# Norm blocks of both layers: statistics taken batch by batch in the loop, and gate product and transpose back as one product

**Trace summary.** How to read it: one execution, slowest core, us unless ns; L and a number is a source line. 1 busy time by engine, 2 the same in 40 slices (tenths; PEclk the granted TensorE clock), 3 DMA queues, 4 the chain that set the end, 5 groups by cost and what they waited for, 6 DMA issues and landing times. The chain is left out here.

```text
span 3713.6 us, 76513 instructions
## 1 busy us (share of the span) xinstructions
PE 3164.8 (85%) x23839; PEld 2511.1 (68%) x23840; DVE 2612.8 (70%) x7259; ACT 2022.7 (54%) x4933; POOL 1414.4 (38%) x1776
## 2 busy tenths in 40 slices
PE   5999999999999963999981688888888889548998
PEld 3777777677777753699970477777777777547777
DVE  4898888989888856733336678877877877552444
ACT  3666666666666622155540567667666667213443
POOL 1111111111111111277761566666666667214430
PEclk9999999999999965999995899999999989657999
DMA  3000000000000002011113000000000000011111
GB/s 84 1 1 0 0 0 0 0 0 0 0 0 0 1 12 93 14 47 47 46 53 89 1 2 2 1 2 2 1 2 2 1 2 2 29 69 32 39 38 29
DMA packets 75265, 69.39 MB, mean 19 GB/s; under 512 B 17681, under 2 KB 66961, under 8 KB 74401
## 3 DMA queue, kind: packets, MB, share of 16 engines
q1 hardware_dynamic: 53744, 35.79, 3.3%
q0 software_dynamic: 12832, 26.31, 2.6%
q10 hardware_dynamic: 8448, 4.20, 0.4%
HBM read 44.76 MB, written 21.50 MB: 18 GB/s over the span
## 5 line engine op out<-in xcount | busy, mean ns | idle before, releaser
L529 ACT ACTIVATE PN<-duo,nmax 128x512 f32<-128x512 f32 (+3 forms) x1024 | 526.5, 526 | 370.7 <-DVE nmax L415 366.5
L1574 DVE TENSOR_SCALAR PT<-duo 128x384 int32<-128x384 int32 (+1 forms) x768 | 413.5, 593 | 224.8 <-PE duo L1763 217.9
L498 POOL TENSOR_TENSOR RB<-rec,one 128x256 f32<-128x256 f32 x256 | 156.7, 612 | 1089.3 <-DVE rec L423 1089.3
L415 DVE CUSTOM_DVE_ANT_0 duo<-duo,maskW 128x512 f32<-128x512 f32 (+3 forms) x1024 | 470.2, 520 | 32.9 <-PE duo L594 32.7
L1651 ACT ACTIVATE PT<-PT 128x384 f32<-128x384 f32 (+1 forms) x768 | 374.3, 558 | 152.3 <-DVE PT L1574 152.3
L593 PE MATMUL duo<-KH,QS 128*128 128x256 f32 (+2 forms) x1024 | 372.1, 374 | 5.1 <-ACT PN L529 1.7
L614 PE MATMUL duo<-ident,PN 128*128 128x128 f32 x2560 | 360.7, 279 | 12.8 <-DVE PT L436 11.6
L614 PEld LDWEIGHTS duo<-ident,PN 128*128 128x128 f32 x2560 | 277.9, 141 | 92.5 <-DVE PT L436 55.6
L627 PE MATMUL duo<-PT,V 128*64 128x512 f32 (+3 forms) x2048 | 332.0, 445 | 0.2
L436 DVE COPY PT<-duo 128x512 f32<-128x512 f32 x384 | 261.1, 680 | 88.5 <-PE duo L614 83.2
L1472 POOL TENSOR_TENSOR PT<-PT,Dg 128x256 f32<-128x256 f32 x256 | 196.5, 768 | 326.9 <-ACT PT L1651 322.1
(11 more groups left out here) (375 smaller groups left out, 7942.5 us busy)
## 6 DMA issues: line engine op xcount, KB each, us to landing
rows<-hn_h SPq DMA_DIRECT2D x32, 256.0 KB, 2.3
W<-in_w SPq DMA_DIRECT2D x3, 1792.0 KB, 13.0
X<-in_x SPq DMA_DIRECT2D x16, 256.0 KB, 5.5
yg<-ffn SPq DMA_DIRECT2D x16, 256.0 KB, 3.7
yg<-ffn ACTq DMA_DIRECT2D x16, 256.0 KB, 4.1
Y<-in_w SPq DMA_DIRECT2D x2, 2048.0 KB, 10.0
out<-X SPq DMA_DIRECT2D x16, 256.0 KB, 2.3
hg<-rows,idx POOLq DMA_INDIRECT x136, 2.6
```

Of the source, the lines that this page charges most:

```text
L415: ins = nc.vector.tensor_tensor_reduce(out=tile, in0=tile, in1=maskW[:, (NT - 1 - i) * P:S], scale=-1.0, scalar=-MASKED, op0=ALU.add, op1= ...
L529: ins = act.activation(PN[:, h % 4, pc:pc + (i + 1) * P], bank[(3 * h + k) % SRING][:, c:c + (i + 1) * P], ACT.Exp, bias=nmax[:, h % 2, i: ...
L1574: nc.vector.tensor_scalar(PT[:, h % PRING, c:c + w].bitcast(I32), bank[(3 * h + k) % SRING][:, m:m + w].bitcast(I32), 0x7FFFFFFF, None, AL ...
```

**Old kernel.**

| what | value |
|---|---|
| time, median of 3 runs | 3715.48 us (3710.27 to 3718.64) |
| the profiled execution: time, span | 3715.29 us, 3713.6 us |
| busy, whole span | PE 3164.8 us (85%), DVE 2612.8 (70%), ACT 2022.7 (54%), POOL 1414.4 (38%) |
| layer 0: first statistics to the last eviction of rows | 1343.62 to 1426.92 us |
| granted clock, 1343.0 to 1371.5 and 1371.5 to 1430.0 | 0.50 and 0.50 |
| busy in 1371.5 to 1430.0 (58.5 us) | PE 53.53 us, PEld 52.60, DVE 23.31, ACT 21.99, POOL 0.17 |
| layer 1: normed rows begin, last eviction of rows ends | 3209.51 us, 3264.92 us |
| busy in 3209.5 to 3266.0 (56.5 us) | PE 53.52 us, PEld 52.60, DVE 23.31, ACT 22.00, POOL 0.00 |

**Task.**

```python
def _layernorm(x, axis=-1, eps=1e-05):
    m = jnp.mean(x, axis=axis, keepdims=True)
    v = jnp.var(x, axis=axis, keepdims=True)
    return (x - m) / jnp.sqrt(v + eps)
...
    # x: (16, 512, 128) float32, the input after the seeds are drawn
    h = _layernorm(x, axis=-1) * (1 + ca) + sa
    x = x + ga * _L0_attn_ref(h, L0_attn_K, L0_attn_V, L0_attn_WQ, L0_attn_WK, L0_attn_WV, L0_attn_WO)
    h = _layernorm(x, axis=-1) * (1 + cb) + sb
    x = x + gb * _L0_ffn_ref(h, L0_ffn_gate_w, L0_ffn_w1, L0_ffn_w2, L0_ffn_w3)
...
    h = _layernorm(x, axis=-1) * (1 + ca) + sa
    x = x + ga * _L1_attn_ref(h, L1_attn_W)
    h = _layernorm(x, axis=-1) * (1 + cb) + sb
    x = x + gb * _L1_ffn_ref(h, L1_ffn_router_w, L1_ffn_w1, L1_ffn_b1, L1_ffn_w2, L1_ffn_b2)
...
# _L0_ffn_ref begins with the scores of 8 experts for every token
        x = hidden_states.reshape(-1, Hd)
        scores = x @ gate_w.T
...
# _L1_ffn_ref likewise
        scores = jax.nn.softmax(jnp.einsum('bsd,ed->bse', x, router_w), axis=-1)
```

**Change tried.** The statistics, their aggregation and the power are taken batch by batch inside the loop, with two buffers. VectorE takes the sums of batch b + 1 ahead of the norming of batch b, and the moments of batch b + 1 behind it, and GpSimd's power has 4 values per partition, 16 times. GpSimd copies the identity beside the gate's 8 columns (IG, 136 columns). Instead of a gate product and a transpose per tile, TensorE multiplies hT2 with IG, so that rows and scores lie side by side in one PSUM tile. ScalarE evicts both (128x544), and VectorE copies the scores from there to SC. The last two batches are unrolled, as the first two were before.

```diff
@@ -728,37 +728,39 @@
 
         def hidden_rows(tag, gate_in, rows, SC):
 
-            s_in, s_st, s_var, s_rstd, s_norm, s_xt, s_h, s_sc, s_bk, s_hn, s_ev = (
-                sem(f"{tag}_{n}") for n in ("in", "st", "var", "rstd", "norm", "xt", "h", "sc", "bk", "hn", "ev"))
+            s_in, s_ig, s_st, s_ag, s_var, s_rstd, s_norm, s_xt, s_h, s_bk, s_hn, s_ev = (
+                sem(f"{tag}_{n}") for n in ("in", "ig", "st", "ag", "var", "rstd", "norm", "xt", "h", "bk", "hn", "ev"))
             s_out = [sem(f"{tag}_out{n}") for n in range(2)]
-            ALL = B * NT
+            W = P + E
             with ExitStack() as mem:
-                gateT = sb(mem, f"gate_{tag}", [P, E])
-                bnA = sb(mem, f"bn_{tag}", [P, ALL, 6])
-                mvA = sb(mem, f"mv_{tag}", [P, ALL, 2])
-                rsA = sb(mem, f"rstd_{tag}", [P, ALL])
+                IG = sb(mem, f"ig_{tag}", [P, W])
+                bn2 = sb(mem, f"bn_{tag}", [P, 2, NT, 6])
+                mv2 = sb(mem, f"mv_{tag}", [P, 2, NT, 2])
+                rs2 = sb(mem, f"rstd_{tag}", [P, 2, NT])
                 mod2 = sb(mem, f"mod_{tag}", [P, 2, 2])
                 xn2 = sb(mem, f"xn_{tag}", [P, 2, NT, D])
                 hT2 = sb(mem, f"hT_{tag}", [P, 2, S])
-                hn2 = sb(mem, f"hn_{tag}", [P, 2, NT, D])
-
-                def run(eng, step, tail):
+                hn2 = sb(mem, f"hn_{tag}", [P, 2, NT, W])
+
+                def run(eng, step, tail=lambda eng: None):
 
                     for b in range(2):
-                        step(eng, b, b, True)
-                    with eng.Fori(1, B // 2) as k:
+                        step(eng, b, b, True, False)
+                    with eng.Fori(1, B // 2 - 1) as k:
                         for par in range(2):
-                            step(eng, 2 * k + par, par, False)
+                            step(eng, 2 * k + par, par, False, False)
+                    for par in range(2):
+                        step(eng, B - 2 + par, par, False, par == 1)
                     tail(eng)
 
                 with nc.Block() as block:
                     @block.sync
                     def _(sp):
-                        sp.dma_start(gateT[:, :], gate_in).then_inc(s_in, 16)
-
-                        def step(sp, b, par, first):
+                        sp.dma_start(IG[:, P:W], gate_in).then_inc(s_in, 16)
+
+                        def step(sp, b, par, first, final):
                             sp.wait_ge(s_hn, b + 1)
-                            sp.dma_start(rows[bass.ds(b * S, S), :].rearrange("(i p) d -> p i d", p=P), hn2[:, par, :, :])\
+                            sp.dma_start(rows[bass.ds(b * S, S), :].rearrange("(i p) d -> p i d", p=P), hn2[:, par, :, 0:P])\
                                 .then_inc(s_out[par], 16)
 
                         def tail(sp):
@@ -769,40 +771,57 @@
 
                     @block.gpsimd
                     def _(pool):
-                        pool.wait_ge(s_var, 1)
-                        pool.tensor_tensor(rsA[:, :], mvA[:, :, 1], half[:, 0:1].broadcast_to([P, ALL]), ALU.pow).then_inc(s_rstd, 1)
+                        pool.tensor_copy(IG[:, 0:P], ident[:, :]).then_inc(s_ig, 1)
+
+                        def step(pool, b, par, first, final):
+                            pool.wait_ge(s_var, b + 1)
+                            pool.tensor_tensor(rs2[:, par, :], mv2[:, par, :, 1], half[:, :], ALU.pow).then_inc(s_rstd, 1)
+
+                        run(pool, step)
 
                     @block.vector
                     def _(dve):
                         def row(n):
                             return X[:, bass.ds(n, 1), :].rearrange("p o d -> p (o d)")
 
-                        for n in range(ALL):
-                            nc.vector.bn_stats(bnA[:, n, :], X[:, n, :])
-                        nc.vector.tensor_copy(mod2[:, 0, :], modT[:, 2:4, 0]).then_inc(s_st, 1)
-                        dve.wait_ge(s_st, 1)
-                        for n in range(ALL):
-                            nc.vector.bn_aggr(mvA[:, n, :], bnA[:, n, :])
-                        nc.vector.tensor_copy(mod2[:, 0, :], modT[:, 2:4, 0]).then_inc(s_st, 1)
-                        dve.wait_ge(s_st, 2)
-                        nc.vector.tensor_scalar(mvA[:, :, 1], mvA[:, :, 1], LN_EPS, None, ALU.add).then_inc(s_var, 1)
-                        dve.wait_ge(s_rstd, 1)
-
-                        def scores_out(b, par):
-                            dve.wait_ge(s_sc, b + 1)
-                            nc.vector.tensor_copy(SC[:, bass.ds(b * NT, NT), :],
-                                                  bank[2 + par][:, 0:NT * E].rearrange("p (i e) -> p i e", i=NT)).then_inc(s_ev, 1)
-
-                        def step(dve, b, par, first):
+                        def sums(b, par):
+                            for i in range(NT):
+                                last = nc.vector.bn_stats(bn2[:, par, i, :], row(b * NT + i))
+                            last.then_inc(s_st, 1)
+
+                        def moments(b, par, first):
+                            dve.wait_ge(s_st, b + 1)
                             if not first:
                                 dve.wait_ge(s_h, b - 1)
                             nc.vector.tensor_copy(mod2[:, par, :], modT[:, 2:4, bass.ds(b, 1)].rearrange("p k o -> p (k o)"))
                             for i in range(NT):
-                                n = b * NT + i
-                                last = nc.vector.tensor_scalar(
-                                    xn2[:, par, i, :], row(n), mvA[:, bass.ds(n, 1), 0], rsA[:, bass.ds(n, 1)],
-                                    ALU.subtract, ALU.mult)
+                                last = nc.vector.bn_aggr(mv2[:, par, i, :], bn2[:, par, i, :])
+                            last.then_inc(s_ag, 1)
+                            dve.wait_ge(s_ag, b + 1)
+                            nc.vector.tensor_scalar(mv2[:, par, :, 1], mv2[:, par, :, 1], LN_EPS, None, ALU.add).then_inc(s_var, 1)
+
+                        def rows_in(b, par, first):
+                            dve.wait_ge(s_rstd, b + 1)
+                            if not first:
+                                dve.wait_ge(s_xt, b - 1)
+                            for i in range(NT):
+                                last = nc.vector.tensor_scalar(xn2[:, par, i, :], row(b * NT + i), mv2[:, par, i, 0:1],
+                                                               rs2[:, par, i:i + 1], ALU.subtract, ALU.mult)
                             last.then_inc(s_norm, 1)
+
+                        def scores_out(b, par):
+                            dve.wait_ge(s_hn, b + 1)
+                            nc.vector.tensor_copy(SC[:, bass.ds(b * NT, NT), :], hn2[:, par, :, P:W]).then_inc(s_ev, 1)
+
+                        sums(0, 0)
+                        moments(0, 0, True)
+
+                        def step(dve, b, par, first, final):
+                            if not final:
+                                sums(b + 1, 1 - par)
+                            rows_in(b, par, first)
+                            if not final:
+                                moments(b + 1, 1 - par, first and b == 0)
                             if not first:
                                 scores_out(b - 2, par)
 
@@ -818,9 +837,11 @@
                             act.wait_ge(s_bk, b + 1)
                             if not first:
                                 act.wait_ge(s_out[par], 8 * (b - par))
-                            act.activation(hn2[:, par, :, :].rearrange("p i d -> p (i d)"), bank[4 + par], ACT.Copy).then_inc(s_hn, 1)
-
-                        def step(act, b, par, first):
+                                act.wait_ge(s_ev, b - 1)
+                            act.activation(hn2[:, par, :, :].rearrange("p (g j) d -> p g j d", g=2),
+                                           duo[1 + par][:, :, 0:2 * W].rearrange("p g (j d) -> p g j d", j=2), ACT.Copy).then_inc(s_hn, 1)
+
+                        def step(act, b, par, first, final):
                             act.wait_ge(s_xt, b + 1)
                             if not first:
                                 act.wait_ge(s_bk, b - 1)
@@ -836,19 +857,13 @@
                         def back(b, par, first):
                             pe.wait_ge(s_h, b + 1)
                             if not first:
-                                pe.wait_ge(s_ev, b - 1)
-                            for i in range(NT):
-                                last = nc.tensor.matmul(bank[2 + par][:, i * E:(i + 1) * E], hT2[:, par, i * P:(i + 1) * P],
-                                                        gateT[:, :], start=True, stop=True)
-                            last.then_inc(s_sc, 1)
-                            if not first:
                                 pe.wait_ge(s_hn, b - 1)
                             for i in range(NT):
-                                cols = slice(i * P, (i + 1) * P)
```

(7 more changed lines are left out.)

**Outcome.** The edit saved 1.6% of the run time.

| | before | after |
|---|---|---|
| time, median of 4 runs | 3714.52 us (3710.27 to 3718.64) | 3655.15 us (3650.46 to 3656.80) |
| ratio, 95% interval | | 0.9838 (0.9821 to 0.9855) |
| span of the profiled execution | 3713.6 us | 3655.1 us |

The kernel is 59.4 us faster. From the first statistics to the start of the next block, the norm block of layer 0 took 86.2 us before (1343.6 to 1429.8) and 53.5 us after (1344.6 to 1398.1). That of layer 1 took 86.3 us (3181.6 to 3267.9) and 54.1 us (3155.3 to 3209.4). So both together are 64.9 us shorter, while the span is 58.5 us shorter. The other 6.4 us went to parts whose code did not change. The attention of layer 1, measured from its first VectorE subtraction into QG to its last, took 1039.9 us before and 1043.3 us after, and the experts of layer 0 took 1.2 us more. The first statistics also began 1.0 us later.

The account below looks back on a forecast made before the run. VectorE was to limit the new norm loop at about 3.1 us per batch. Nearly 25 us ahead of it plus 3 in it, 28 per block less one, made 54 for two: 3715.5 - 54 = 3661.5, rounded to 3662 us (3648 to 3679).

Parts of the forecast that it names:

- nearly 25 us per block: Ahead of the loop in each norm block: 27.8 us serial part falls to some 3 us for one batch.
- 3.1 us per batch: In the norm loop: VectorE's work near 2.9 us plus a short stall, instead of 3.30 us per batch.
- 3 us saved per block: In the norm loop: 16 batches, each 0.2 us shorter, give 3 us per block.
- one for start and end: At each norm block's start and end: 1 us taken off the summed gain of 28 us per block.
- VectorE takes over: In the norm loop: VectorE replaces TensorE as the limit, at about 3.1 us per batch.
- 2.9 us of its own work: VectorE per batch: statistics 0.78, norming 1.14, aggregation 0.27, and some 0.7 us for epsilon, two small copies and handovers.
- a short stall for the power: VectorE in the loop: a short wait per batch, since only the next statistics cover GpSimd's 1.0 us power.
- The rival that would have made it slower: Norm loop: serial VectorE-GpSimd handovers, 5.2 us per batch, 30 us lost per block, about 3726 us; slower by over 0.2%: 0.03.
- The 2.7 us per batch: TensorE in the loop: four transposes and eight 136-column passes, at 0.22 us per 128-column transpose, instead of 3.30 us.
- whatever TensorE's clock does: In the norm loop: VectorE's limit of about 3.1 us per batch holds at any TensorE clock.
- passed on to the end: Both norm blocks run alone between neighbours, so their whole gain, 54 us for two, reaches the kernel's end.

**Why the prediction was right in direction and size, and which terms were not.**

The prediction was 3662 us (3648 to 3679), and the kernel takes 3655.15 us, against 3714.52 us before.

**The main cause: the serial part ahead of the loop is gone.** Before, VectorE took all 64 statistics (12.47 us) and aggregations (4.32 us), and GpSimd the 64 powers (10.52 us), while TensorE and ScalarE stood still. The first norming began 27.88 us after the first statistics, and now it begins 2.69 us after them. That is 25.2 us in each of the two blocks, 50.4 of the 64.9 us that the two blocks got shorter. With this part of the change alone, the gate product and the transpose kept apart, the two blocks were 47.7 us shorter and the kernel took 3675.15 us against 3716.21 us. The prediction said "nearly 25 us per block" for this, and this step held.

**The loop gave more than was said.** The prediction had 3.1 us per batch and 3 us saved per block, less one for start and end. Measured from the first norming to the end of the last eviction, layer 0 took 55.4 us before and 48.0 us after, so 7.4 us less. The term of the batch was mis-sized: it takes 2.90 us from norming to norming where 3.1 was predicted, so 16 times 0.41, or 6.6 us, instead of 3. The other 0.8 us is the end, which was booked as a loss of 1. Most of this shows behind the last norming: from there to the end of the last eviction it took 10.05 us before, since TensorE lagged behind the normings, and 4.5 us after. With the statistics alone in the loop the same stretch from first norming to last eviction took 56.9 us, so this gain comes with the merged product.

**What limits the new loop was half right.** The prediction said that VectorE takes over, with 2.9 us of its own work and a short stall for the power. The loop has two limits that take turns, since one pass of it has two batches. In layer 0 one batch takes 2.80 us and is closed by a round: VectorE norms (1.03 us), aggregates and adds the epsilon, GpSimd takes its power (1.01 us), and VectorE norms the next batch 0.03 us after it. The statistics fit behind that power. The next batch takes 3.00 us and is closed by VectorE's own work, with the power over 0.24 us before; 0.33 us of it is a pause at the start of a pass, for which the profile shows no wait. The last two batches stand outside the loop, have no pause and take 2.80 us each. With the statistics of 14 of the 16 batches left out, they took 2.80 us as well, and in the loop VectorE waited 1.1 us for GpSimd in every batch. That loop took 2.97 us per batch, since its norming began 0.15 to 0.24 us after the power. With the powers of 14 of the 16 batches left out instead, the batches took 2.58 and 2.91 us. So VectorE's own work was 2.75 us in the mean, not 2.9, and the number came out near although the predicted limit sets only every other batch.

**The rival that would have made it slower did not come.** It had a batch of 5.2 us, with VectorE and GpSimd strictly in series and the power slowed by VectorE's traffic. The power took 1.01 us in the loop (1006 to 1052 ns over 32 of them), just as in the attention blocks before, and the statistics ran beside it.

**The merged product is worth about half here of what it is worth alone.** Alone, with the statistics still ahead of the loop, it brought a batch to 2.29 us and the kernel to 3678.08 us against 3716.21 us; the two blocks were 33.2 us shorter. On top of the statistics in the loop it takes the kernel from 3675.15 to 3655.15 us, and the two blocks are 17.3 us shorter by it. There the batch is 2.90 us, set by VectorE and GpSimd, so the rest of the gain has nowhere to go: 47.7 us for the statistics alone and 33.2 us for the product alone make 80.9, and both together gave 64.9 us. The 2.7 us per batch that the prediction gave TensorE at the low clock was near: the four transposes took 0.71 and the product 1.91 us.

**The clock.** The prediction said that VectorE sets the pace "whatever TensorE's clock does", and that held as far as three steps show. The clock rose from 0.50 to 1.00 at 1356.4 us, in the loop. The normings of batches 0 to 3 were at 1347.33, 1350.13, 1353.13 and 1355.99 us, 2.89 us apart at the low clock, and they were 2.90 us apart at the full one. So the full clock shortens mainly the end. The last two products took 2.13 us of weight loads and the last transposes 0.42, where one product took 1.91 and the transposes 0.71 us at the low clock. From that, about 2 us per block is an estimate of what it gave (2 x 1.91 - 2.13, and 0.71 - 0.42).

**A part of the gain went elsewhere.** The prediction passed on to the end whatever the two blocks gain, and this step did not hold in full: the blocks got 64.9 us shorter and the kernel 59.4 us. The loss hides a part of what the loop gave beyond the forecast, which is luck for the total. The attention of layer 1, whose code is the same, took 1039.9 us in the profile before and 1043.3 us after. Over the six kernels that were profiled it took between 1036.5 and 1044.8 us. It was shortest with the product alone and longest, 1043.3 to 1044.8, in the four kernels with the statistics in the loop. Its mean granted clock was 0.94 with the product alone and 0.93 in the others, so the clock may explain the shortest one but not the rest. Why it differs was not found. With the statistics alone it was 4.7 us longer and the experts of layer 0 were 3.2 us longer, which is most of why that kernel gained 41.1 us in time and 47.7 us in the blocks.

**What to carry to other kernels.**

A preamble that does one kind of work for all batches while the busiest engine of the loop stands still costs its full length, and software pipelining of one batch ahead takes all but one batch of it away, if the engines have room per batch. When work is moved into a loop, look for the round through a second engine and not only at the sum of one engine's work: here the round of 2.80 us closed every other batch, and its 1.0 us of GpSimd hid 0.8 us of VectorE beside it. Look also at the unrolled batches beside those in the loop: a pause of 0.33 us per pass made the difference between 2.80 and 3.00 us. A change that puts work into a loop takes up part of the room that another change makes there, so neither's value is read from its run alone, and the time behind the last batch belongs in the sum too.

**What the runs showed of the hardware that was not expected.**

The granted clock went with the mix of TensorE instructions. With four transposes, eight passes of an 8-column gate product and four transposes back per batch, TensorE was busy for 53.40 of 56.90 us and the clock stayed at 0.50 to the end, also without an idle stretch of 28 us ahead of the loop. With four transposes and eight passes of the 136-column product it rose to 1.00 some 9 us into the loop, although TensorE was busy for only 6.54 us of the first 9.8. With this product and the idle stretch kept ahead of the loop it rose too. The Trainium skill, in "TensorE: Matmul & The Clock Gate", Part 4 (PE-mode transpose), says that the full clock does not engage for transpose mode, since it does not count as TensorE being busy in the same way. The runs agree for a loop in which half of the instructions are transposes and the other half narrow products; which of the two kinds holds the clock down was not separated.

Merging two operations on the same weights paid for itself in TensorE's time even at the low clock: the eight weight loads of the 136-column product took 1.91 us there, where the eight for the gate took 1.83 and the four transposes back another 0.90 us. The 128 further columns cost 0.08 us over eight passes.

GpSimd's power took 10.52 us for 64 values per partition and 1.01 us for 4, so about 0.16 us for each further value and 0.37 us ahead of them ((10.52 - 1.01) / 60, and 1.01 - 4 x 0.16). The Trainium skill, in "GPSIMD Engine Reference", section 3.1, puts a fixed part of each instruction down to two dispatch hops in software and to the eight cores waiting for the slowest. The two durations agree with a fixed part of that kind, and what it consists of no run here shows. Cutting the power into 16 pieces made GpSimd's work longer, 16.2 instead of 10.5 us per block, and the kernel faster.
